# Expert weight splits in one row over the groups, and another order of work where shared tiles and experts meet

### Which function is being tuned?

```python
# attention sublayer: x1 = x + layernorm(lightning_attention(layernorm(x)) @ w_out.T + b_out)
def _moe_forward(hidden_states, ...):          # of layernorm(x1), 4096 tokens, H = 512
    shared = jnp.einsum('ti,hi->th', jax.nn.silu(x @ sh_gate_w.T) * (x @ sh_up_w.T), sh_down_w)   # I_SH = 1408
    probs = jax.nn.softmax((x @ router_weight.T).astype(jnp.float32), axis=-1)
    top_v, top_i = jax.lax.top_k(probs, TOP_K)                                                     # 2 of 8
    top_v = top_v / top_v.sum(axis=-1, keepdims=True)
    ...
    for e in range(E):
        gu = x @ gate_up_proj[e].T
        gate, up = (gu[:, :I_MOE], gu[:, I_MOE:])                                                  # I_MOE = 352
        cur = jax.nn.silu(gate) * up @ down_proj[e].T
        out = out + cur * combine[:, e:e + 1]
    out = out + jax.nn.sigmoid(x @ shared_gate_w.T) * shared
x = x1 + layernorm(_moe_forward(layernorm(x1), ...))
```

### What was edited?

A plan, `split_plan`, puts all split pieces of groups 1 to 38 in one row and deals them to the subtiles: at most four to a subtile unless a piece is due (WG at the latest in the subtile before its group, WD in its group's first subtile), and none more than one group ahead of the subtile's own. In a subtile the first piece stands after HT, the second after XT, the rest at the end; before, the second subtile of a group had none after HT. The load of the gate/up weights follows the last WG piece, that of the down weights the last WD piece. Where shared tiles end and experts begin, the first GU piece goes ahead of the last shared DN, and two of the four evictions (EV) go behind the rest of subtile 0. Where experts end, the first part of the last shared block (a split, a load and GA) goes between the last HT and the last MD.

```diff
--- before.py
+++ after.py
@@ -55,6 +55,7 @@
 DT = 3
 DROWS = (P, P, I_MOE - 2 * P)
 XG = 8
+SPLITS_PER_STEP = 4
 FW = 16
 LEAD = 8
 FINALS_FROM, FINALS_TO = 4, 4
@@ -183,45 +184,60 @@
     return out
 
 
+def split_plan():
+
+
+    queue = [(kind, g, n) for g in range(1, NG) for kind, count in (("WG", KT), ("WD", DT)) for n in range(count)]
+    plan = []
+    for j in range(NJ):
+        step = []
+        while queue:
+            kind, g, n = queue[0]
+            due = GROUP.index(g) - (kind == "WG") <= j
+            if not due and (g > GROUP[j] + 1 or len(step) == SPLITS_PER_STEP):
+                break
+            step.append(queue.pop(0))
+        plan.append(step)
+    return plan
+
+
 def moe_step(j):
 
     live = j < NJ
-    g, s = (GROUP[j], PART[j]) if live else (NG, 0)
-    last = live and s == SUBS[g] - 1
+    splits = list(SPLIT_PLAN[j]) if live else []
     out = []
 
-    def split(kind, n):
-        if g + 1 < NG and live:
-            out.append((kind, g + 1, n))
+    def split():
+        if splits:
+            kind, g, n = splits.pop(0)
+            out.append((kind, g, n))
+            if kind == "WG" and n == KT - 1 and g + 2 < NG:
+                out.append(("rgu", g + 2))
+            if kind == "WD" and n == DT - 1 and g + 1 < NG:
+                out.append(("rdn", g + 1))
 
     if live:
         out += [("GU", j, 0)]
     if j:
         out += [("HT", j - 1)]
-    if s == 0:
-        split("WG", 0)
+    split()
     if live:
         out += [("GU", j, 1)]
         if j + 1 < NJ:
             out += [("XT", j + 1)]
-    split("WG" if s == 0 else "WD", 1 if s == 0 else 0)
+    split()
     if live:
         out += [("GU", j, 2), ("GU", j, 3), ("MS", j)]
     if j:
         out += [("MD", j - 1), ("yo", j - 1)]
         if j >= 3 and j - 3 + XG < NJ:
             out += [("xg", j - 3 + XG)]
-    for n in ((2, 3) if s == 0 else (1, 2)):
-        split("WG" if s == 0 else "WD", n)
-    if live and SUBS[g] == 1:
-        for n in range(DT):
-            split("WD", n)
-    if live:
-        if s == 0 and g + 3 < NG:
-            out += [("rgu", g + 3)]
-        if last and g + 2 < NG:
-            out += [("rdn", g + 2)]
+    while splits:
+        split()
     return out
+
+
+SPLIT_PLAN = split_plan()
 
 
 def final_chunk(q):
@@ -280,10 +296,15 @@
             stage = 3 * (n - INTERLEAVED) + i - 10
             if 0 <= stage < 6:
                 seq += [("SP", stage)]
-    seq += ffn_last(F_MOE - 1)
-    seq += [("xti", BEFORE)]
-    for j in range(NJ + 1):
+    ends = ffn_last(F_MOE - 1)
+    cut = ends.index(("EV", BEFORE - 1, 2))
+    start, tail = moe_step(0), moe_step(NJ)
+    seq += ends[:2] + start[:1] + ends[2:cut] + [("xti", BEFORE)] + start[1:] + ends[cut:]
+    for j in range(1, NJ):
         seq += moe_step(j)
+    after = [part for n in range(F_MOE, NF) for part in ffn_parts(n)]
+    seq += tail[:1] + after[0] + tail[1:]
+    after[0] = []
     queue = []
     for i, group in enumerate(FINAL_GROUPS):
         if group[0] >= LAST:
@@ -293,11 +314,10 @@
             queue += [loads + [("FA", q)]]
         queue += [[("FR", i)]] + [final_chunk(q) for q in group]
     queue[-1] += [("fx", c) for c in range(NC)]
-    parts = [part for n in range(F_MOE, NF) for part in ffn_parts(n)]
     given = 0
-    for i, part in enumerate(parts):
+    for i, part in enumerate(after):
         seq += [p for p in part if p[0] not in ("EV", "sho")]
-        upto = max(0, (i - FINALS_FROM + 1) * len(queue) // (len(parts) - FINALS_FROM - FINALS_TO))
+        upto = max(0, (i - FINALS_FROM + 1) * len(queue) // (len(after) - FINALS_FROM - FINALS_TO))
         for p in queue[given:upto]:
             seq += p
         given = max(given, upto)
```

### What does the profiler show before the change?

One profiled execution on the slowest core, in us unless ns is written; L12 is line 12 of the kernel. 1 busy time (PEld: TensorE's weight loads), 2 busy tenths in 40 slices (PEclk: granted clock), 3 DMA queues, 4 the chain that ended last, 5 costly groups with the idle time before them and its releaser, 6 DMA issues.

```text
span 2069.9 us, 28246 instructions
## 1 busy us (share of the span) xinstructions
PE 1924.6 (93%) x10000; PEld 1560.1 (75%) x10000; DVE 1212.6 (59%) x2874; ACT 960.5 (46%) x1928; POOL 433.8 (21%) x444
## 2 busy tenths in 40 slices
PE   6788999899989999999999999999999999999996
PEld 5566677677767777767777777777998989899875
DVE  4555664574665574574575555664666666666466
ACT  4333343443443443443354334344666666666453
POOL 2301001001001001101000100120455555555222
PEclk9889999999999999999999999999999999999999
DMA  8976246336246337326435334565888988888597
GB/s 279 365 253 207 64 133 231 118 106 224 93 156 208 113 109 242 132 96 214 156 106 199 131 120 143 166 224 173 220 245 247 249 245 239 258 239 244 121 274 179
DMA packets 138378, 389.26 MB, mean 188 GB/s; under 512 B 16944, under 2 KB 17088, under 8 KB 131328
## 3 DMA queue, kind: packets, MB, share of 16 engines
q0 software_dynamic: 50256, 204.91, 33.4%
q1 hardware_dynamic: 87552, 182.49, 27.0%
q10 hardware_dynamic: 432, 0.07, 0.0%
HBM read 281.87 MB, written 105.53 MB: 187 GB/s over the span
## 4 chain that ended last, share of the span: by engine, by line
PE 57%; DVE 6%; DMA 3%; ACT 2%; issue 2%; SPq 1%; POOL 1%; DVEq 0%; ACTq 0%; POOLq 0%
PE banks L728 17%; PE banks L730 16%; PE banks L729 16%; PE banks L795 2%; PE banks L916 1%; DMA moe_dn_raw<-w_dn,w_index 1%; PE banks L922 1%; DMA xT_lo<-xt_scratch 1%; PE banks L809 1%; PE banks L802 1%; PE banks L815 1%; DMA ffn_w_raw<-w_ffn 1%; DVE ffn_gate_up_lo L1376 0%; PE banks L761 0%; SPq L700 0%
## 5 line engine op out<-in xcount | busy, mean ns | idle before, releaser
L728 PE MATMUL banks<-xT_hi,ffn_gate_up_hi 128*128 128x512 f32 x704 | 297.9, 423 | 14.6 <-DMA xT_lo<-xt_scratch 6.2
L730 PE MATMUL banks<-xT_hi,ffn_gate_up_lo 128*128 128x512 f32 x704 | 278.7, 396 | 0.0
L729 PE MATMUL banks<-xT_lo,ffn_gate_up_hi 128*128 128x512 f32 x704 | 278.2, 395 | 0.0
L728 PE MATMUL banks<-moe_gu_hi,moe_xT_hi 128*128 128x352 f32 x592 | 204.8, 346 | 3.0 <-DVE moe_xT_lo L1400 3.0
L994 ACT COPY q_one_head<-qT 32x128 f32<-32x128 f32 x512 | 151.0, 295 | 104.2 <-PE banks L795 98.9
L1393 DVE TENSOR_TENSOR moe_gu_lo<-moe_gu_raw,moe_gu_hi 128x704 fp32r<-128x704 f32 x156 | 135.3, 887 | 97.7 <-ACT moe_gu_hi L1051 97.7
L730 PE MATMUL banks<-moe_gu_hi,moe_xT_lo 128*128 128x352 f32 x592 | 191.2, 323 | 0.0
L729 PE MATMUL banks<-moe_gu_lo,moe_xT_hi 128*128 128x352 f32 x592 | 190.5, 322 | 0.0
L728 PEld LDWEIGHTS banks<-xT_hi,ffn_gate_up_hi 128*128 128x128 f32 x704 | 134.8, 191 | 59.9 <-issue 12.7
L633 POOL DMA_INDIRECT ffn_out<-moe_y,moe_x x74 | 119.2, 1610 | 201.0 <-ACT moe_y L1077 201.0
L729 PEld LDWEIGHTS banks<-xT_lo,ffn_gate_up_hi 128*128 128x128 f32 x704 | 135.0, 192 | 31.6 <-issue 6.7
(11 more groups left out here) (273 smaller groups left out, 4408.1 us busy)
## 6 DMA issues: line engine op xcount, KB each, us to landing
ffn_w_raw<-w_ffn SPq DMA_DIRECT2D x176, 384.0 KB, 3.2
att_w_hi<-att_w_split SPq DMA_DIRECT2D x112, 256.0 KB, 3.7
att_w_lo<-att_w_split SPq DMA_DIRECT2D x112, 256.0 KB, 4.5
x_normed_by_expert<-x_normed POOLq DMA_DIRECT2D x26, 771.0 KB, 18.2
x_in<-x SPq DMA_DIRECT2D x32, 256.0 KB, 4.8
x<-x SPq DMA_DIRECT2D x32, 256.0 KB, 5.4
out<-x POOLq DMA_DIRECT2D x32, 256.0 KB, 2.7
fin_ffn_out<-ffn_out SPq DMA_DIRECT2D x32, 256.0 KB, 8.5
```

The source lines that it names most:

```text
L728: pe.matmul(out_ap, l_hi, r_hi, start=start, stop=False)
L729: pe.matmul(out_ap, l_hi, r_lo, start=False, stop=False)
L730: return pe.matmul(out_ap, l_lo, r_hi, start=False, stop=stop)
```

### How fast was the old version?

| | |
|---|---|
| time, median of 3 runs | 2072.4 us (2069.81 to 2073.74) |
| profiled execution | 2071.72 us, span 2069.9 us |
| mean granted TensorE clock | 0.981 |
| TensorE busy | 1924.6 us, 93% of the span |
| VectorE busy | 1212.6 us, 59% |
| ScalarE busy | 960.5 us, 46% |
| GpSimd busy | 433.8 us, 21% |
| DMA moved | 389.26 MB, mean 188 GB/s |

### What was predicted before the run?

The prediction took TensorE to bound the span, so only its waits and slow stretches could be won. It summed 11.2 + 3.2 - 0.5 - 1.0 = 12.9 us, taking 2072.4 to 2059.5 us, range 2052 to 2067.

### What happened to the run time?

Run time stayed within half a per cent, down by 0.18%.

| | before | after |
|---|---|---|
| time, median of 20 runs each | 2073.77 us | 2070.89 us |
| lowest to highest | 2068.82 to 2078.55 us | 2065.29 to 2074.51 us |
| ratio, 95% interval | | 0.9982, 0.9974 to 0.9990 |
| profiled execution, its span | 2071.72 us, 2069.9 us | 2071.81 us, 2070.0 us |
| mean granted TensorE clock | 0.981 | 0.982 |

The kernel is faster by 3.7 us (0.0018 of 2073.8; the ratio is that of the means, the medians lie 2.9 us apart), where 12.9 us were forecast. Nothing was added or taken out: both run 28246 instructions and move 389.26 MB.

What follows compares the result with a forecast made beforehand.

Steps and rivals of the forecast that it cites:

- Short groups: At the four one-subtile groups, moving down splits one subtile on wins 11.2 us of 16.4 lost, leaving 5.2 us of waits.
- Start: Around the last shared down product and the second subtile's transposed tile, waits shrink: 3.2 us won back.
- The 35 full groups: In their second subtile the first down split stands ahead of the x transpose's copy; late loads stall: 1 us lost.
- the strongest way to the other side: Late down loads cost 0.6 us in each full group, 21 us in all, about 2079 us; chance of slower 0.04.
- End: A shared product fills a 1.41 us wait, but the last expert product and scatter-add come later: 0.5 us lost.

Runs made afterwards that it cites:

- run 28246: Not a follow-up run: the kernels before and after the change both execute 28246 instructions.

### Why was the prediction wrong?

It forecast 2059.5 us, within 2052 to 2067; the kernel takes 2070.89 us, a ratio of 0.9982 (0.9974 to 0.9990) to before. The side was right and the size was not: 3.7 us against 12.9. A gain of 0.18% lies in the band of under 0.2%, which had been given a chance of 0.09.

- **The main cause was in no term of the sum.** The prediction judged the border between shared block and experts by TensorE, ScalarE and VectorE alone and left out GpSimd's queue. Putting two evictions of the last shared block at the end of the first subtile of the experts also put their stores to HBM behind the load of a group's gate/up weights, 1.44 MB (128 rows of 2816 floats). The two stores took 9.1 and 9.3 us to land instead of 2.3 and 2.4, the first scatter-add waited 9.37 us for them, and the load of group 2's down weights behind it was issued 6.3 us later against the order of the subtiles. ScalarE waited 7.58 us for them, TensorE 5.39 us, and it went on at a granted clock of 0.50: 8.45 us in all. With that load alone moved behind the two stores the loss was 0.00 us and the kernel took 2064.99 us, 0.9958 (0.9939 to 0.9977) of before: a gain of 8.7 us (4.8 to 12.6) instead of 3.7. With the border order alone, and the old splits, the loss was there too (6.27 us), and the time was that of before (0.9997, 0.9981 to 1.0013).
- **Short groups: 11.2 us gained was too much; the traces show 7.2.** At the four groups of one subtile the plan spreads seven splits of weights over two subtiles. The loss before had been read rightly, 16.4 us against 16.8 by all four. What stays was taken as one wait of 1.3 us each, 5.2 us, and is 9.65 us. The one foreseen is there: 1.81, 1.27, 1.06 and 2.30 us in the profile. What was missed is a second one three subtiles on, 0.95 us at the first and 1.59 us at the third short group, where the down load stands on GpSimd behind a scatter-add and a gather and then holds the silu. That the place of the early down split causes the rest was shown at the first short group: when no down split was drawn ahead right behind others, its loss fell from 2.67 to 0.29 us. The loads were no earlier for it: ScalarE waited up to 2.65 us for them still, but ahead of the x transpose's copy, which has that much slack, and no longer ahead of the hidden transpose's copy (a wait of 2.37 us there cost 1.29) or the silu (2.90 us cost 0.90). The same edit put seven splits back into the other three, which then lost 7.15 to 8.89 us each, once 2.89 us of wait for gate/up splits and once more behind the next down load, and the kernel took 2079.91 us. The term holds some luck of the clock too: before, the waits of 2.22, 2.85 and 2.73 us at three short groups were followed by 3.7 us at a mean granted clock of 0.55, 0.67 and 0.63; in the changed kernel none of the waits there was (1.00 each time).
- **Start (a product pulled ahead, two evictions put back): 3.2 us gained, measured 3.67.** Right: the wait ahead of the last shared down product fell from 1.49 to 0.54 us, the one for the second transposed tile from 3.01 to 0.29, and with the border order alone 3.7 us were won as well.
- **The 35 full groups (a down split ahead of the x transpose's copy): 1 us lost, measured 1.0.** Right: the split's new place costs only where a load is late, and little (a wait of ScalarE of 2.12 us at 1512.19 us cost TensorE 0.17). This slack is also what the strongest way to the other side rested on (0.6 us in each of 35 groups); it did not come.
- **End (a shared product ahead of the last expert product): 0.5 us lost, measured 0.5 us gained, which the runs can't tell from nothing.** The stretch from the last hidden transpose to the end takes 116.8 us after; three other kernels with this border have 115.56, 114.73 and 118.47, the two with the old one 117.3 and 117.06. The later last product was rightly seen: its scatter-add is issued 6.3 us after the last hidden transpose instead of 5.3. But the loads that it gates went out sooner, 12.02 us after the transpose in all four kernels with the new border, against 13.63 in the kernel before.

The five differences of the traces make 1.9 us, the timed ratio 3.7 us, 2.1 to 5.4 by its interval; single executions differ by several us in the same kernel (the stretch ahead of the border, the same in both, took 2.0 us more in the trace of after), so the terms are good for the split of the cause and less for the total. The splits alone gave 0.9989 (0.9976 to 1.0003), which can't be told from no change.

On the late stores, the Trainium skill's page "DMA: Bandwidth & Descriptors", section "Two DMAs through the same engine are not ordered", says that within one queue of one DMA engine descriptors start in order. By that rule a store issued behind a large load of the same queue waits for its descriptors; the traces agree: the two stores took 9.1 and 9.3 us to landing behind the load, 2.3 and 2.6 us with the load moved behind them. That the order of the issues decides is shown; whether the stores waited in the queue or shared the DMA engines with the load, no run here separates.

### What carries over to other kernels?

When work is moved to fill a wait of the bounding engine, follow each moved piece into every queue that it feeds: here an eviction moved by a few us on ScalarE changed which of two DMAs of GpSimd came first, and that cost more than the wait that had been filled. Ask of a single-buffered load when it can be issued at the earliest, and what stands behind its consumer on that engine: a wait of 2.4 us cost 1.3 us ahead of one copy, and one of 2.65 us cost less than 0.1 ahead of another. Spreading work evenly helps only when the data of each piece can be there. Add up a part of the kernel by the distance of a mark that every tile has: it finds losses that lie outside the places one looked at.

### What did the runs show of the hardware?

A wait costs twice when the clock falls after it: after 5.39 us without work TensorE's clock was 0.50 (1.2 GHz) for the next 5 us, and 5.39 us of wait became 8.45 us of loss. A shorter wait of 1.53 us ahead of a down product of the changed kernel (at 1581.15 us) was followed by full speed (1.00 over the next 3.7 us).

The length of the wait doesn't settle it. At the start of the experts, in the same order of matmuls, TensorE waited 3.01 us in the kernel before and 3.02 us in the kernel with the splits alone. First before, then the splits alone, each with the table of the next 4 us (busy time of each engine; granted clock, DMA share, GB/s):

```profile
1446.82 0.40 PE L728 MATMUL banks<-moe_gu_hi,moe_xT_hi 128*128 128x352 f32 x1 [3.01 <-DVE moe_xT_lo L1400]
```

```profile
1446.80:1450.80 4.00, 3.98 (x26) 3.70 (x27) 3.41 (x6) 2.56 (x5) 0.97 (x1) 1.00 0.00 0
```

```profile
1448.99 0.63 PE L744 MATMUL banks<-moe_gu_hi,moe_xT_hi 128*128 128x352 f32 x1 [3.02 <-DVE moe_xT_lo L1416]
```

```profile
1449.00:1453.00 4.00, 4.00 (x15) 3.92 (x16) 3.44 (x6) 2.24 (x4) 0.99 (x1) 0.50 0.00 0
```

One was followed by full speed, the other by half of it. In the kernel before a wait of 2.22 us (at 1561.32) was followed by 0.55, one of 3.16 us (at 1798.84) by 1.00. The loss at a late load is therefore not in proportion to its lateness, and a microsecond or two of difference between two traces can be the clock alone.

Two of the 0.25 MB stores issued 1 us behind a 1.44 MB gather needed 9.1 and 9.3 us to land; the median of such stores is 2.6 us.
